# Reordered first loads, earlier Wo and w2 loads, second layernorm by halves, and folded softmax sums in a transformer layer

### What does this kernel compute?

```python
def layer(x, Wq, Wk, Wv, Wo, w13, w2, norm_w):      # x: 4 x 2048 x 2048, f32
    # attention: 16 heads of 128; masked scores are set to 0, and still count in the softmax
    h = layernorm(x)
    q, k, v = heads(h @ Wq), heads(h @ Wk), heads(h @ Wv)
    scores = einsum('bthd,bshd->bhts', q, k) * tril(ones(T, T))
    attn = softmax(scores / T ** 0.5)
    x = x + merge(einsum('bhts,bshd->bthd', attn, v)) @ Wo
    # feed-forward: hidden 5632, inputs rounded to 8-bit steps per row
    xq = quant_input(layernorm(x))
    x1, x3 = split(einsum('bsd,fd->bsf', xq, w13))
    inner = rmsnorm(square(relu(x1)) * x3, norm_w, 1e-5)
    return x + einsum('bsh,dh->bsd', quant_input(inner), w2)

def quant_input(x):
    s = 127.0 / clip(max(abs(x)), 1e-05, None)
    return clip(round(x * s), -128.0, 127.0) / s
```

### Which lines change?

- First loads: x blocks 1 to 15 go with the weights through one queue (GpSimd's) in a written order, with eight x buffers in place of three; block 0 comes in halves, from SP and ScalarE.
- Attention: in `high_low` and its GpSimd counterpart the upper 64 partitions of the sums are added to the lower 64, and high and low parts of the result lie in the two halves of one tile, so `sums` is one matmul. One `head_out` moves to the next head's step 0; `fill_counts` leaves 4 units to a head's last step; the first K tile of a head moves ahead of the S tile.
- Wo: `wo[2]` and `wo[3]` are issued after step 2 of the last head, x1s[0] and x1s[1] sooner, x1s[2] once `wo[3]` has landed; the order of the first eight Wo tiles changes.
- LN2: ScalarE normalises a row in halves, VectorE takes the maximum, scales and rounds in halves (the scaling was ScalarE's), and the transposes come one block later. `xqfm` is laid out by row halves.
- w2: the second piece of the first column group is issued after the last tile of the first row half, and the first reloads of x1sp wait for 24 quantised tiles.

```diff
-    m += [("K", _h, 1), ("K", _h, 3)]
+    m = [("K", _h, 1)]   ...  S tile if _h % 4 == 0  ...   m.append(("K", _h, 3))
-WO = [(0, 0), (0, 1), (1, 0), (1, 1), (0, 2), (0, 3), (1, 2), (1, 3)]
+WO = [(0, 0), (0, 1), (1, 0), (1, 1), (0, 2), (1, 2), (0, 3), (1, 3)]
+WO_SCALE = [7, 9] + WO_DONE[2:]
-        upto = [k * total // FILL for k in range(FILL + 1)]
+        upto = [k * (total - 4) // FILL for k in range(FILL + 1)] + [total]
...
-    xin = [place(f"xin{i}", (68 + 8 * i) * KIB, D, F32) for i in range(3)]
+    xin = [place(f"xin{i}", o * KIB, D, F32)
+           for i, o in enumerate((68, 76, 84, 132, 140, 178, 186, 194))]
...
# SP
-        for e in range(4):
-            sy.dma_start(xin[0][:, e * 512:e * 512 + 512], ...)
-        for b in range(1, NB):
-            if b >= 3:
-                sy.wait_ge(a_xh, b - 2)
...
-            sy.dma_start(xin[b % 3][:], xt_d[b * 128:(b + 1) * 128, :]).then_inc(d_x[b % 3], 16)
-        sy.wait_ge(p_pj, last_index("K", H - 1) + 1)
-        for tc in range(2):
-            sy.dma_start(x1s[tc][:], ...)
-        sy.wait_ge(p_s, H * NS)
-        sy.dma_start(x1s[2][:], ...)
+        sy.dma_start(xin[0][:, 0:1024], xt_d[0:128, 0:1024]).then_inc(d_x0[0], 16)
+        sy.wait_ge(a_xh, 8)
+        (identf, masks, nw)
+        sy.wait_ge(p_pj, last_index("K", H - 2) + 1)
+        sy.dma_start(x1s[0][:], ...)
+        sy.wait_ge(p_s, (H - 1) * NS)
+        sy.wait_ge(g_sum, 2 * acc_count((H - 1) * NS + 1, 0))
+        sy.dma_start(x1s[1][:], ...)
+        sy.wait_ge(d_wo[3], 16)
+        sy.dma_start(x1s[2][:], ...)
...
-        sy.wait_ge(p_f, 2 * NT)
+        sy.wait_ge(v_q, 24)
# GpSimd
+        def load_x(b):
+            if b >= 8:
+                g.wait_ge(a_xh, b - 7)
+            g.dma_start(xin[b % 8][:], xt_d[b * 128:(b + 1) * 128, :]).then_inc(d_x[b % 8], 16)
         g.dma_start(identb[:], id_d[:]).then_inc(d_constb, 16)
-        for q in range(4):
-            g.dma_start(wv[:, q * 2048:(q + 1) * 2048], ...)
+        load_x(1)
+        for q in range(3):
+            load_wv0(q)
+        load_x(2)
+        load_wv0(3)
+        load_x(3)
+        load_x(4)
         g.dma_start(wqk[0][:], wqk_d[0]).then_inc(d_wqk[0], 16)
-        g.wait_ge(p_pj, 8)
+        for b in range(5, NB):
+            load_x(b)
...
+                if h == H - 1 and k == 2:
+                    g.wait_ge(p_pj, last_index("K", h) + 1)
+                    g.dma_start(wo[2][:], wo_d[2]).then_inc(d_wo[2], 16)
+                    g.dma_start(wo[3][:], wo_d[3]).then_inc(d_wo[3], 16)
...
-            g.tensor_copy(zhi[0][:], csum[0][:]).then_inc(g_sumh, 1)
-            g.tensor_tensor(zlo[0][:], csum[0][:], zhi[0][:], op=SUB).then_inc(g_hl, 1)
+            g.tensor_copy(csup[0][0:64, :], csum[0][64:128, :]).then_inc(g_sumh, 1)
+            g.tensor_tensor(csup[0][0:64, :], csup[0][0:64, :], csum[0][0:64, :], op=ADD)...
+            g.tensor_copy(zhl[0][0:64, :], csup[0][0:64, :])...
+            g.tensor_tensor(zhl[0][64:128, :], csup[0][0:64, :], zhl[0][0:64, :], op=SUB).then_inc(g_hl, 1)
...
+            if t == LAST_OF_HALF[0]:
+                g.wait_ge(p_f, 2 * t + 2)
+                load_w2(0, 0, 1)
         g.wait_ge(p_f, 2 * NT)
-        load_w2(0, 0, 1)
# TensorE
-            t.matmul(bank(4 + half), onesb[:], zhi[half][:], start=True, stop=False)
-            t.matmul(bank(4 + half), onesb[:], zlo[half][:], start=False, stop=True).then_inc(p_z, 1)
+            t.matmul(bank(4 + half), onesb[:], zhl[half][:], start=True, stop=True).then_inc(p_z, 1)
...
-            if 1 <= tc < NQB - 1 and n + 1 == WO_DONE[tc]:
-                transposes2(tc - 1)
+            if tc >= 2 and n + 1 == WO_DONE[tc]:
+                transposes2(tc - 2)
...
-                    if ti == 1 and x == 1 and c == 7:
-                        transposes2(NQB - 1)
+                    if (ti, x, c) == (1, 1, 2):
+                        transposes2(NQB - 1, (0,))
+                    if (ti, x, c) == (1, 1, 12):
+                        transposes2(NQB - 1, (1,))
# ScalarE
-            s.activation(yb[:], x1s[tc % 3][:], AF.Identity, ...).then_inc(a_y, 1)
-            s.wait_ge(v_s1, tc + 1)
-            s.activation(yb[:], yb[:], AF.Copy, scale=s1[tc % 2]).then_inc(a_z, 1)
+            for u in range(2):
+                s.activation(yb[:, u * 1024:u * 1024 + 1024], x1s[tc % 3][...], AF.Identity, ...).then_inc(a_y, 1)
# VectorE (high_low has the same four operations as GpSimd above, with drains between)
-            v.tensor_scalar(xq[tc % 2][:], yb[:], MAGIC, MAGIC, op0=ADD, op1=SUB).then_inc(v_xqr, 1)
+            for u in range(2):
+                y = yb[:, u * 1024:u * 1024 + 1024]
+                v.tensor_scalar(y, y, s1[tc % 2], MAGIC, op0=MUL, op1=ADD)
+                v.tensor_scalar(xq[tc % 2][:, u * 1024:u * 1024 + 1024], y, MAGIC, None, op0=SUB).then_inc(v_xqr, 1)
```

More of the change, by code:

```diff
@@ L51 @@
 for _h in range(H):
-    m = []
+    m = [("K", _h, 1)]
     if _h % 4 == 0:
         m.append(("S", _h // 4, 0))
-    m += [("K", _h, 1), ("K", _h, 3)]
+    m.append(("K", _h, 3))
     if _h < H - 1:
@@ L89, in fill_counts @@
     if h < H - 1:
-        upto = [k * total // FILL for k in range(FILL + 1)]
+        upto = [k * (total - 4) // FILL for k in range(FILL + 1)] + [total]
     else:
         own = 2 * UNITS["K"]
-        upto = [k * own // 3 for k in range(3)] + [own + k * (total - own) // 8 for k in range(9)]
-    return [upto[k + 1] - upto[k] for k in range(FILL)] + [0]
+        upto = [k * own // 3 for k in range(3)] + [own + k * (total - own) // 8 for k in range(9)] + [total]
+    return [upto[k + 1] - upto[k] for k in range(NS)]
 def acc_count(K, half):
@@ L161, in build_program @@
     mx1 = cols[:, 10:11]
+    mx2 = cols[:, 76:78]
     s1 = [cols[:, 12 + i:13 + i] for i in range(2)]
@@ L181, in build_program @@
     wqk = [place(f"wqk{i}", (148 + 8 * i) * KIB, 2 * D, BF16) for i in range(2)]
[L182 to L187, removed]
+    qf = [place(f"qf{i}", (164 + 8 * i) * KIB, TQ, BF16) for i in range(2)]
+    kf = [place(f"kf{i}", (166 + 8 * i) * KIB, T, BF16) for i in range(2)]
+    pvu = [place(f"pvu{i}", (178 + 2 * i) * KIB, 512, F32) for i in range(2)]
+    csum2 = place("csum2", 182 * KIB, 512, F32)
+    cnt = place("cnt", 170 * KIB, 512, F32)
     rz = [place(f"rz{i}", (184 + 2 * i) * KIB, 512, F32) for i in range(2)]
@@ L192, in build_program @@
     csum = [place(f"csum{i}", (194 + 2 * i) * KIB, 512, F32) for i in range(2)]
-    zhi = [place(f"zhi{i}", (198 + 2 * i) * KIB, 512, BF16) for i in range(2)]
-    zlo = [place(f"zlo{i}", (199 + 2 * i) * KIB, 512, BF16) for i in range(2)]
-    xin = [place(f"xin{i}", (68 + 8 * i) * KIB, D, F32) for i in range(3)]
+    csup = [place(f"csup{i}", (198 + 2 * i) * KIB, 512, F32) for i in range(2)]
+    zhl = [place(f"zhl{i}", (202 + i) * KIB, 512, BF16) for i in range(2)]
+    xin = [place(f"xin{i}", o * KIB, D, F32)
+           for i, o in enumerate((68, 76, 84, 132, 140, 178, 186, 194))]
     xhat = [place(f"xhat{i}", (92 + 4 * i) * KIB, D, BF16) for i in range(2)]
@@ L202, in build_program @@
     xqfm = place("xqfm", 4 * KIB, DC * TQ, BF16)
-    x1s = [place(f"x1s{i}", (148 + 8 * i) * KIB, D, F32) for i in range(3)]
+    x1s = [place(f"x1s{i}", o * KIB, D, F32) for i, o in enumerate((148, 164, 156))]
     yb = place("yb", 132 * KIB, D, F32)
@@ L234, in build_program @@
     d_constb = sem("d_constb")
-    d_x = [sem(f"d_x{i}") for i in range(3)]
+    d_x = [sem(f"d_x{i}") for i in range(8)]
     d_wv0 = [sem(f"d_wv0{i}") for i in range(4)]
     d_wv = sem("d_wv")
-    d_x0 = [sem(f"d_x0{i}") for i in range(4)]
+    d_x0 = [sem(f"d_x0{i}") for i in range(2)]
     d_wqk = [sem(f"d_wqk{i}") for i in range(2)]
@@ L259, in build_program @@
     a_y = sem("a_y")
-    a_z = sem("a_z")
     a_r = sem("a_r")
@@ L329, in sync_program @@
     def sync_program(sy):
-        for e in range(4):
-            sy.dma_start(xin[0][:, e * 512:e * 512 + 512], xt_d[0:128, e * 512:e * 512 + 512]
-                         ).then_inc(d_x0[e], 16)
-        for b in range(1, NB):
-            if b >= 3:
-                sy.wait_ge(a_xh, b - 2)
[L336 to L339, removed]
-            sy.dma_start(xin[b % 3][:], xt_d[b * 128:(b + 1) * 128, :]).then_inc(d_x[b % 3], 16)
-        sy.wait_ge(p_pj, last_index("K", H - 1) + 1)
-        for tc in range(2):
-            sy.dma_start(x1s[tc][:], xt_d[tc * 128:(tc + 1) * 128, :]).then_inc(d_xr[tc], 16)
-        sy.wait_ge(p_s, H * NS)
+        sy.dma_start(xin[0][:, 0:1024], xt_d[0:128, 0:1024]).then_inc(d_x0[0], 16)
+        sy.wait_ge(a_xh, 8)
+        sy.dma_start(identf[:], id_d[:]).then_inc(d_const, 16)
+        sy.dma_start(masks[:], mask_d[:]).then_inc(d_const, 16)
+        sy.dma_start(nw[:], nw_d[:]).then_inc(d_const, 16)
+        sy.wait_ge(p_pj, last_index("K", H - 2) + 1)
+        sy.dma_start(x1s[0][:], xt_d[0:128, :]).then_inc(d_xr[0], 16)
+        sy.wait_ge(p_s, (H - 1) * NS)
+        sy.wait_ge(g_sum, 2 * acc_count((H - 1) * NS + 1, 0))
```

(93 more changed lines are left out.)

12 lines of the change are left out of this document (3 added, 9 removed).

### What does the profiler show before the change?

One profiled execution on the slowest core, in us unless ns is written; L12 is line 12 of the kernel. 1 busy time (PEld: TensorE's weight loads), 2 busy tenths in 40 slices (PEclk: granted clock), 3 DMA queues, 4 the chain that ended last, 5 costly groups with the idle time before them and its releaser, 6 DMA issues.

```text
span 1848.7 us, 25806 instructions; the slowest of 8 cores (1838.0 to 1848.7 us)
## 1 busy us (share of the span) xinstructions
PE 1756.0 (95%) x8588; PEld 822.8 (45%) x8756; DVE 808.9 (44%) x1233; ACT 412.3 (22%) x596; POOL 436.3 (24%) x468
## 2 busy tenths in 40 slices
PE   3889999999999999969999999999999998999999
PEld 2444444444444444424444444444444443444444
DVE  3653554444444457757732222222222258581001
ACT  2443333333333333412221111111111110000000
POOL 0003444444344445600012222222222211000000
PEclk9999999999999999979999999999999999999999
DMA  9532113111311133383254344374343419469321
GB/s 220 169 93 49 24 24 69 24 26 33 73 30 24 24 69 69 80 196 136 92 104 79 69 84 76 69 135 88 71 87 72 71 21 166 107 139 167 93 86 46
DMA packets 27487, 155.01 MB, mean 84 GB/s; under 512 B 3296, under 2 KB 3552, under 8 KB 12768
## 3 DMA queue, kind: packets, MB, share of 16 engines
q0 software_dynamic: 12672, 102.80, 31.5%
q1 hardware_dynamic: 14688, 50.56, 8.0%
HBM read 239.36 MB, written 16.78 MB: 139 GB/s over the span
## 4 chain that ended last, share of the span: by engine, by line
PE 87%; DMA 6%; DVE 2%; issue 2%; ACT 2%; DVEq 1%; POOL 0%; SPq 0%; ACTq 0%; POOLq 0%
PE PS L712 32%; PE PS L521 17%; PE PS L745 15%; PE PS L510 10%; PE PS L668 5%; PE PS L637 3%; DMA xin<-xt 3%; DMA wo<-wo 2%; PE PS L606 1%; PE PS L608 1%; DMA w2s<-w 1%; ACT xhat L786 1%; PE PS L572 0%; PE PS L653 0%; PE PS L561 0%
## 5 line engine op out<-in xcount | busy, mean ns | idle before, releaser
L712 PE MATMUL PS<-xqfm,slab 128*128 128x512 bf16 x2759 | 605.4, 379 | 3.0
L712 PEld LDWEIGHTS PS<-xqfm,slab 128*128 128x128 bf16 x2816 | 275.5, 98 | 331.9 <-issue 0.6
L521 PE MATMUL PS<-lnx,wqk 128*128 128x512 bf16 x1505 | 347.8, 379 | 1.4
L745 PE MATMUL PS<-w2s,arena 128*128 128x512 bf16 x1380 | 305.6, 381 | 8.8 <-DMA w2s<-w 7.1
L1043 DVE TENSOR_TENSOR ut<-PS,rt 128x512 f32<-128x512 f32 x88 | 60.9, 692 | 409.9 <-PE PS L712 409.9
L510 PE MATMUL PS<-wv_sb,lnx 128*128 128x512 bf16 x998 | 231.7, 381 | 2.0 <-DMA wv_sb<-wv 0.6
L521 PEld LDWEIGHTS PS<-lnx,wqk 128*128 128x128 bf16 x1536 | 149.3, 98 | 170.8
L463 POOL TENSOR_TENSOR sqacc<-sqacc,sq 128x512 f32<-128x512 f32 x86 | 108.4, 1260 | 464.8 <-ACT sq L829 464.8
L745 PEld LDWEIGHTS PS<-w2s,arena 128*128 128x128 bf16 x1408 | 138.3, 98 | 175.9 <-issue 12.3
L404 POOL TENSOR_TENSOR csum<-csum,eb 128x512 f32<-128x512 f32 (+3 forms) x112 | 126.3, 1128 | 273.1 <-ACT eb L807 271.5
L807 ACT ACTIVATE eb<-PS 128x1024 bf16<-128x1024 f32 x192 | 154.9, 808 | 93.5 <-DVE PS L958 72.4
(11 more groups left out here) (114 smaller groups left out, 1177.4 us busy)
## 6 DMA issues: line engine op xcount, KB each, us to landing
slab<-w POOLq DMA_DIRECT2D x44, 1024.0 KB, 8.4
w2s<-w POOLq DMA_DIRECT2D x16, 1408.0 KB, 20.6
wqk<-wqk POOLq DMA_DIRECT2D x16, 1024.0 KB, 8.3
xin<-xt SPq DMA_DIRECT2D x15, 1024.0 KB, 10.1
wo<-wo POOLq DMA_DIRECT2D x4, 2048.0 KB, 16.8
x1s<-xt SPq DMA_DIRECT2D x8, 1024.0 KB, 5.2
x1sp<-x1s SPq DMA_DIRECT2D x8, 1024.0 KB, 4.3
ot<-x1sp SPq DMA_DIRECT2D x32, 256.0 KB, 5.3
```

Source lines behind the costliest of these rows:

```text
L521: ins = t.matmul(bank(pb), wqk[a % 2][:, w0 + c * 128:w0 + c * 128 + 128], lnx[:, c * T + b * 512:c * T + b * 512 + 512], start=(c == 0), ...
L712: ins = t.matmul(bank(b0 + x), slab[fb % 4][:, x * D + c * 128:x * D + c * 128 + 128], xqfm[:, c * TQ + hf * 512:c * TQ + hf * 512 + 512], ...
L745: ins = t.matmul(bank(b), arena[:, f * TQ + hf * 512 + j * 128:f * TQ + hf * 512 + j * 128 + 128], w2s[slot][:, (f % 11) * 512:(f % 11) * ...
```

### How fast was the old version?

| | |
|---|---|
| time, median of 3 runs | 1853.29 us (1849.89 to 1855.72) |
| profiled execution, its own time | 1850.28 us |
| its span on the slowest core (core 6) | 1848.7 us |
| TensorE matmuls busy | 1756.0 us, 95% of the span |
| VectorE, GpSimd, ScalarE busy | 808.9, 436.3, 412.3 us |
| chain that ended last | PE 87%, DMA 6%, DVE 2%, issue 2%, ACT 2% |
| mean granted TensorE clock, core 6 | 0.990 |

### What did the forecast say?

The prediction took TensorE, busy 95% of the span, to bound the kernel; 14 + 15 + 7 + 6.8 - 1 - 2 = about 40 us faster gave 1814 us, between 1799 and 1830.

### Faster or slower?

New time over old: 0.9726, so faster.

The changed kernel took 1803.19 us (median of 4, 1800.96 to 1803.66) against 1854.24 us (median of 4): a ratio of 0.9726, 95% interval 0.9707 to 0.9745, so 51 us faster.

A forecast was written before the change was run, and what follows sets the result against it.

The forecast's parts named there:

- First loads, 14 us forecast: While the first blocks load: one ordered queue with eight x buffers starts V tiles some 10 us sooner; 14 us gained.
- Output projection, 15 us less 2 forecast: Start of output projection: waits for wo (8.6 us) and rounded row (6.0 us) go, with a little clock; 15 us gained.
- The 2 us charged for the extra VectorE pass: LN2 stage: the extra VectorE pass over each row may cost 2 us at the stage's end.
- w2, 7 us forecast: The 7.1 us wait of TensorE for w2s should go; 7 us gained.
- Folded sums, a gain of 6.8 less 1 us forecast: Attention: one matmul of 0.21 us fewer in each of 32 sums, 6.8 us gained; longer chain gives back 1 us.
- The way to the other side: Folded sums' longer chain delays exp buffers and PV accumulators about 3 us per head, 48 against 40: about 1861 us; slower, 0.03.

### Why was the prediction right, and which of its steps were wrong?

The change made the kernel 51 us faster (1854.24 to 1803.19 us) because TensorE, which is busy 97% of the span after, stands idle less in four places that follow one another: by the stages of the profiled executions 12.2 us before the first scores, 8.9 in the heads, 16.8 in the output projection and 9.7 in the w2 passes, less 0.9 in the w13 stage, 46.8 us in all between the profiled executions. The forecast was 1814 us in a range of 1799 to 1830, by a sum of about 40 us. The direction and most of the places were right; that the total came within 11 us owes something to luck, by errors that partly cancel, one of them with the wrong sign. The stage figures below are of the slowest core.

**First loads, 14 us forecast, 12.2 found.** The waits for ScalarE's xhat fell from 39.2 to 22.9 us and the first V matmul came 8.3 us sooner (29.4 to 21.1). The reason given was one ordered queue with eight x buffers. The queue is less than half of it: with x put back on a queue of its own, beside the weights, the stage lost 5.5 us and the kernel 5.8 (1809.03), and the first V matmul still came at 21.0 us. So its earlier start is not the queue's doing. The rest goes with the eight x buffers and the split first load, by subtraction.

**Output projection, 15 us less 2 forecast, 16.8 found.** The places were right: both waits, 8.6 us for wo and 6.0 us for the rounded row, are gone, and the mean clock of the stage is 0.97 in place of 0.93. The weight between them was not: with the loads of wo and x1s late again the kernel lost 3.9 us and the stage 3.1, with the second layernorm and its transposes as before 7.4 and 7.4. About 3 of the other 6.3 us go with the new order of the first Wo tiles, which puts one more tile ahead of the first that needs the last piece of wo (an estimate); the rest was not isolated. The 2 us charged for the extra VectorE pass "at its end" came out as the 0.9 us that the w13 stage lost: it took 612.4 us after, 611.5 before, and 611.4 with the second layernorm as before, and TensorE's wait for the rounded rows there was 0.8 us.

**w2, 7 us forecast, 9.7 found.** With the piece loaded late again (and other parts undone that lie elsewhere) this stage lost 7.1 us, of which 5.2 were the wait. The forecast took only the wait, 7.1 us, and left out the clock behind it. In the kernel before, TensorE had a clock of 0.50 for the 3.58 us after the wait, the lower of the clock's two levels (1.2 GHz of 2.4), and 0.92 over the next 7.7 us. At full clock that work would take some 2.4 us less (an estimate from these two stretches), nearly all of the 2.6 us that were missed. The later reloads of x1sp lie in this stage too and were not tried alone.

**Folded sums, a gain of 6.8 less 1 us forecast, a loss of 10.0 found.** This step failed. It counted the matmul that is taken away (0.21 us, 32 times) and two more short operations "which have room", going by VectorE's busy share. With the sums unfolded and all else changed, the kernel took 1793.18 us, 10.0 less than with the fold; with only query half 1, VectorE's half, unfolded, 1793.21. So VectorE's fold costs the whole 10.0 us, some 13.4 (an estimate) before the 3.4 that its 16 matmuls save, and GpSimd's fold is worth about 1 us. The 10.0 are a difference between chips. Within one execution of each, from the first score matmul to the first w13 matmul, the eight cores took 756.8 to 760.3 us with the fold and 750.1 to 750.2 without it, so the loss is 6.6 to 10.2 us by core. VectorE has room on average, but its fold sits at the end of a head in front of the mask and of `pvu`, in order on one engine. From the merge of the sums to the start of `pvu` it took 5.19 us, against 3.03 with that half unfolded, and TensorE's wait for `pvu` before the sums was 10.5 us in all against 0.2. Of the 10.5 us, 10.0 fell at the ends of the last five heads, where no V tiles are left in the projection stream to cover the chain. Behind the longest of these waits, 3.4 us ahead of the last sums matmul, the clock was 0.50 for 3.5 us, against 1.00 unfolded. It also averaged 0.93 over 630 to 680 us, but there the first of the waits (1.4 us) stands among matmuls of 8 columns, and four of the eight cores had 1.00 there with waits of like size, so that part is not shown to be the fold's. The way to the other side that the prediction named is this mechanism, priced at 48 us for all 16 heads; only the last, without V tiles, paid.

**The heads, nothing forecast beyond the fold.** This is the term that was left out. Without the fold the stage is 17.3 us shorter than before (642.1 against 659.4): the projection stream keeps four matmuls for the last step of each head, `head_out` moves to the next head and a K tile comes first. With the old spreading alone put back the stage lost 9.7 us, and TensorE's waits for exp went from 2.3 to 9.4 us. In the kernel before they were 11.7 us, 19 waits of at most 2.2 us, and the prediction did not price them. The other 7.6 us of the 17.3 go with the later `head_out` and the K tile, not tried alone. This omission (17.3) and the fold (8.4 in the heads, with the sign turned) explain why the total still fell in the range: 8.9 us found against 5.8 forecast.

Had the fold been left out, the kernel would have been 57 us faster than before by the medians taken beside each other (1850.59 and 1793.18 us), instead of 51.

### What carries over to other kernels?

Price an added operation by where it stands in its engine's order and who waits behind it, in the shortest iteration of the loop, and not by the engine's mean busy share: here 2.2 us more at the end of a head, on an engine that is half idle, cost more than 32 matmuls were worth. Halving the partitions of an operation saved nothing here, on VectorE or on GpSimd. And where TensorE bounds the kernel, keep a few independent matmuls for each step that ends in another engine's result: many waits of half a microsecond add up to as much as one large one.

### What did the runs show of the hardware?

A VectorE operation over 64 partitions took as long as one over 128: the cast to bf16 of 512 elements 419 ns at the least over 64, and 426 over 128 in the kernel without the fold. A GpSimd addition of two 512-element f32 operands took 1258 ns in the mean over 64 partitions and 1330 over 128.

```profile
L947 DVE CAST zhl<-csup x16: 419/1224/1227, 164.8 to 766.7; 64x512 bf16<-64x512 f32 x16
```

```profile
L939 DVE CAST zhi<-csum x16: 426/427/428, 163.2 to 757.7; 128x512 bf16<-128x512 f32 x16
```

The median of the first is 1224 ns. In the folded head at 704 us of the changed kernel, the cast began at 706.35, while a GpSimd addition ran from 705.87 to 707.29, and ended at 707.57, 0.28 us after it. The subtraction behind it began at 707.64, during the GpSimd addition of 707.43 to 708.58, and ended at 709.13; in the last head, with no GpSimd addition beside it, the same operation took 0.68 us. Each of the two VectorE operations thus ran on until shortly after the GpSimd operation that had begun first, 0.28 and 0.55 us. The additions are those of the next head. With the fold the cast met them in 15 of 16 heads; without it the cast stayed at 427 ns in all 16, and the subtraction took 0.69 us in 14 and 1.65 in two. But the kernel before, with the same short chain, had both at the long times in 15 heads:

```profile
L925 DVE TENSOR_TENSOR zlo<-csum,zhi 128x512 bf16<-128x512 f32 x14 | 20.8, 1487 | 1.0
L923 DVE CAST zhi<-csum 128x512 bf16<-128x512 f32 x14 | 16.9, 1206 | 1.3
```

So the length of the chain alone does not decide it, and part of what the kernel without the fold gained over the kernel before may lie here; that was not tried alone.

The Trainium skill, page "SBUF — State Buffer", section "Who interferes with whom", says that a VectorE cast in a two-port mode, or an operation with two SBUF inputs against a GpSimd operation that reads SBUF, takes ports that both engines share, and that "Whoever issues first gets the shared pair for the whole instruction". By that rule, the trace agrees: 1.22 us in place of 0.42 and 1.49 in place of 0.69. The Trainium skill, page "VectorE: DVE Perf Modes", section "Rules for kernel authors", advises to keep the number of chained VectorE operations small. The trace agrees: four chained operations in place of two took 2.16 us more from the merge to `pvu`, of which 0.8 us is the cast beside GpSimd (1.22 us in place of 0.42).
